# One 128-row block for the half blocks of gate and up, with its activations on partitions 64 to 127

### What does this kernel compute?

```python
HID = 704
def _qlinear(x, wq, scale):
    W = (wq.astype(jnp.float32) - 128.0) * scale[:, None]
    return jnp.einsum('bsd,hd->bsh', x, W)
gate = _silu(_qlinear(x, wq_gate, s_gate))     # 256 -> 704
up = _qlinear(x, wq_up, s_up)                  # 256 -> 704
ffn = _qlinear(gate * up, wq_down, s_down)     # 704 -> 256
...
x = x + ga * attention(h)
h = _layernorm(x, axis=-1) * (1 + cb) + sb
x = x + gb * ffn(h)
```

### What was edited?

The two half blocks (64 rows of gate, 64 rows of up) are put into one block of 128 columns of the weights: gate in columns 0 to 63, up in columns 64 to 127. There are 22 weight blocks in place of 24, in the preparing stage, in the scratch tensor and in the last stage. The last block's products land in one bank of PSUM; SiLU reads partitions 0 to 63 and writes 64 to 127, and the activations of this block and the matching rows of down are on partitions 64 to 127. Its down products contract over 64 rows. The order of the down products changes too: the full blocks of token groups 0 and 2, then the half blocks of 0 and 2, then all of 1 and of 3; both waits for the residual banks stand ahead of them. In the preparing stage four clears become one and the load of down becomes two.

```diff
+BLOCKS = [(n, a, b) for n in range(2) for a in range(DH) for b in range(HB - n)]
...
+PART = [slice(0, DH * HB * P), slice(DH * HB * P, len(BLOCKS) * P)]
...
+    def weights(n, a, hb):
+        at = P * BLOCKS.index((n, a, hb))
+        return slice(at, at + P)
...
+    def rows(hb):
+
+        return slice(P - HLAST, P) if hb == HB - 1 else slice(0, P)
...
-            e.activation(self.AH[:, hb, :], self.AF[:, hb, :], ACT.Copy).then_inc(self.act_high, 1)
+            e.activation(self.AH[self.rows(hb), hb, :], self.AF[self.rows(hb), hb, :], ACT.Copy).then_inc(self.act_high, 1)
...
-            e.activation(self.WTH[:, n, :, :], self.WTF[:, n, :, :], ACT.Copy).then_inc(self.w_high, 1)
+            e.activation(self.WTH[:, PART[n]], self.WTF[:, PART[n]], ACT.Copy).then_inc(self.w_high, 1)
...
-                e.activation(self.SG[:, hb % 2, :], self.ps[:, 2 + 2 * (hb % 2), :], ACT.Silu).then_inc(self.silu_done, 1)
+                gate = slice(0, HLAST) if hb == HB - 1 else slice(0, P)
+                e.activation(self.SG[self.rows(hb), hb % 2, :], self.ps[gate, 2 + 2 * (hb % 2), :], ACT.Silu).then_inc(self.silu_done, 1)
...
-                v.tensor_tensor(self.AF[:, hb, :], self.ps[:, 3 + 2 * (hb % 2), :], self.SG[:, hb % 2, :], ALU.mult).then_inc(self.act_ready, 1)
+                r, up = self.rows(hb), 2 + 2 * (hb % 2) + (hb < HB - 1)
+                v.tensor_tensor(self.AF[r, hb, :], self.ps[r, up, :], self.SG[r, hb % 2, :], ALU.mult).then_inc(self.act_ready, 1)
...
-                for n in range(2):
+                for n in range(2 if hb < HB - 1 else 1):
...
-            for k in range(2):
-                if c + 1 < NC:
-                    e.wait_ge(self.residual_added, 2 * (c + 1) + k + 1)
-                else:
-                    e.wait_ge(self.out_ready, 2 * (c - 1) + k + 1)
-                for m in range(2):
-                    b = 2 * k + m
-                    for hb in range(HB):
-                        if b == 0:
-                            e.wait_ge(self.act_low, HB * c + hb + 1)
-                        cols = slice(P * b, P * b + P)
-                        for n, (o, w) in enumerate(((self.AH, self.WDH), (self.AH, self.WDL), (self.AL, self.WDH))):
-                            last = t_.matmul(self.ps[:, 6 + k, D * m:D * m + D], o[:, hb, cols], w[:, hb, :],
-                                             start=(hb == 0 and n == 0), stop=(hb == HB - 1 and n == 2))
-                last.then_inc(self.down_ready, 1)
+            if c + 1 < NC:
+                e.wait_ge(self.residual_added, 2 * (c + 1) + 2)
+            else:
+                e.wait_ge(self.out_ready, 2 * (c - 1) + 2)
+            for b, blocks in ((0, range(HB - 1)), (2, range(HB - 1)), (0, [HB - 1]), (2, [HB - 1]), (1, range(HB)), (3, range(HB))):
+                k, m = divmod(b, 2)
+                cols = slice(P * b, P * b + P)
+                for hb in blocks:
+                    r = self.rows(hb)
+                    if b == 0:
+                        e.wait_ge(self.act_low, HB * c + hb + 1)
+                    for n, (o, w) in enumerate(((self.AH, self.WDH), (self.AH, self.WDL), (self.AL, self.WDH))):
+                        last = t_.matmul(self.ps[:, 6 + k, D * m:D * m + D], o[r, hb, cols], w[r, hb, :],
+                                         start=(hb == 0 and n == 0), stop=(hb == HB - 1 and n == 2))
+                if b % 2:
+                    last.then_inc(self.down_ready, 1)
...
-                e.dma_start(WTF[:, n, :, :].rearrange("p a h -> p (a h)"), ffn_d[:, n, :]).then_inc(weights_landed, 16)
+                e.dma_start(WTF[:, PART[n]], ffn_d[:, n, 0:PART[n].stop - PART[n].start]).then_inc(weights_landed, 16)
...
-                    e.wait_ge(ffn_cleared, 4)
+                    e.wait_ge(ffn_cleared, 1)
...
-                    e.dma_start(FI[2][:, :, 0:HID], wq_down_ffn.rearrange("(a p) n -> p a n", p=P)).then_inc(ffn_down_landed, 16)
+                    for there, here in ((slice(0, (HB - 1) * P), slice(0, (HB - 1) * P)), (slice(HB * P - HLAST, HB * P), slice((HB - 1) * P, HID))):
+                        e.dma_start(FI[2][:, :, there], wq_down_ffn[:, here].rearrange("(a p) n -> p a n", p=P)).then_inc(ffn_down_landed, 16)
...
-                        for b in range(HB):
+                        for b in range(HB - n):
                             v.tensor_scalar(FW[n][:, b, :], FI[n][:, b, :], ZERO_POINT, fsc[:, n, b:b + 1], ALU.subtract, ALU.mult).then_inc(ffn_dequant, 1)
```

More of the change, by code:

```diff
@@ L160, in __init__ @@
         self.ov = out.rearrange("a (t p) d -> p (a t) d", p=P)
+    @staticmethod
+    def weights(n, a, hb):
+        at = P * BLOCKS.index((n, a, hb))
+        return slice(at, at + P)
+    @staticmethod
+    def rows(hb):
+        return slice(P - HLAST, P) if hb == HB - 1 else slice(0, P)
     def nth(self, c, g):
@@ L304, in low_act @@
             e.wait_ge(self.act_high, HB * c + hb + 1)
-            v.tensor_tensor(self.AL[:, hb, :], self.AF[:, hb, :], self.AH[:, hb, :].bitcast(F32), ALU.subtract).then_inc(self.act_low, 1)
+            r = self.rows(hb)
+            v.tensor_tensor(self.AL[r, hb, :], self.AF[r, hb, :], self.AH[r, hb, :].bitcast(F32), ALU.subtract).then_inc(self.act_low, 1)
         for n in range(2):
             e.wait_ge(self.w_high, n + 1)
-            v.tensor_tensor(self.WTL[:, n, :, :], self.WTF[:, n, :, :], self.WTH[:, n, :, :].bitcast(F32), ALU.subtract).then_inc(self.w_low, 1)
+            v.tensor_tensor(self.WTL[:, PART[n]], self.WTF[:, PART[n]], self.WTH[:, PART[n]].bitcast(F32), ALU.subtract).then_inc(self.w_low, 1)
         add_and_measure(0)
@@ L395, in tensor @@
                         for a in range(DH):
-                            last = t_.matmul(self.ps[:, 2 + 2 * (hb % 2) + n, :], w[:, n, a, P * hb:P * hb + P], h[:, a, :],
+                            last = t_.matmul(self.ps[:, 2 + 2 * (hb % 2) + n, :], w[:, self.weights(n, a, hb)], h[:, a, :],
                                              start=(k == 0), stop=(k == 5))
@@ L482, in build @@
             WVH = sb(later, "wvo_hi", [P, PAIRS, D], F32R)
-            WTF, WTL = full_then_low("wt_lo", [P, 2, DH, HB * P])
+            WTF, WTL = full_then_low("wt_lo", [P, 2 * DH * HB * P])
             hH = sb(later, "hH", [P, DH, C], F32R)
@@ L487, in build @@
             OH = [sb(later, "out_hi_even", [P, PAIRS, C], F32R), OH_odd]
-            WTH = sb(later, "wt_hi", [P, 2, DH, HB * P], F32R)
+            WTH = sb(later, "wt_hi", [P, 2 * DH * HB * P], F32R)
             WDF, WDL = full_then_low("wdn_lo", [P, HB, D])
@@ L619, in build @@
             FTh = hT[:, :, :].rearrange("p a b -> p (a b)")
-            FT = [FTh[:, 0:DH * HB * P], FTh[:, DH * HB * P:2 * DH * HB * P], FTD[:, :]]
+            FT = [FTh[:, PART[0]], FTh[:, PART[1]], FTD[:, :]]
             rope_tmp = WR[:, :, :].rearrange("p g r -> p (g r)")[:, 0:TT * ROPE // 2].rearrange("p (k t r) -> p k t r", k=2, r=ROPE // 2)
@@ L699, in _ @@
                     e.dma_start(ropeN[:, :, :, :], rope_nat.rearrange("k (t p) r -> p k t r", p=P)).then_inc(rope_landed, 16)
-                    e.wait_ge(ffn_cleared, 4)
+                    e.wait_ge(ffn_cleared, 1)
                     for n, w in enumerate((wq_gate, wq_up_ffn)):
                         e.dma_start(FI[n][:, 0:HB - 1, :], w[0:(HB - 1) * P, :].rearrange("(b p) d -> p b d", p=P)).then_inc(ffn_landed, 16)
-                        e.dma_start(FI[n][0:HLAST, HB - 1, :], w[(HB - 1) * P:HID, :]).then_inc(ffn_landed, 16)
+                        e.dma_start(FI[0][HLAST * n:HLAST * n + HLAST, HB - 1, :], w[(HB - 1) * P:HID, :]).then_inc(ffn_landed, 16)
                     for k in range(2):
                         e.dma_start(RT[:, 0, k, :], rope_q[k, :, W * SETS[0][0]:W * SETS[0][0] + W]).then_inc(set_landed[0], 16)
-                    e.dma_start(FI[2][:, :, 0:HID], wq_down_ffn.rearrange("(a p) n -> p a n", p=P)).then_inc(ffn_down_landed, 16)
+                    for there, here in ((slice(0, (HB - 1) * P), slice(0, (HB - 1) * P)), (slice(HB * P - HLAST, HB * P), slice((HB - 1) * P, HID))):
+                        e.dma_start(FI[2][:, :, there], wq_down_ffn[:, here].rearrange("(a p) n -> p a n", p=P)).then_inc(ffn_down_landed, 16)
                     e.dma_start(WO[:, :, :], wo.rearrange("(a p) n -> p a n", p=P)).then_inc(wo_landed, 16)
@@ L727, in _ @@
                     for n in range(2):
-                        e.dma_start(ffn_d[:, n, :], FT[n]).then_inc(ffn_stored, 16)
+                        e.dma_start(ffn_d[:, n, 0:PART[n].stop - PART[n].start], FT[n]).then_inc(ffn_stored, 16)
                     swap_halves(e, 2)
@@ L750, in _ @@
                     e.memset(ones[:, :], 1.0)
[L751 to L754, removed]
+                    e.memset(FI[2][:, :, (HB - 1) * P:HB * P - HLAST], 0).then_inc(ffn_cleared, 1)
                     e.dma_start(qnw[:, :], q_norm_w.rearrange("(p a) -> p a", a=1)).then_inc(small_landed, 16)
@@ L759, in _ @@
```

(17 more changed lines are left out.)

### What did one profiled run look like?

One profiled execution on the slowest core, in us unless ns is written; L12 is line 12 of the kernel. 1 busy time (PEld: TensorE's weight loads), 2 busy tenths in 40 slices (PEclk: granted clock), 3 DMA queues, 4 the chain that ended last, 5 costly groups with the idle time before them and its releaser, 6 DMA issues.

```text
span 1082.5 us, 16667 instructions
## 1 busy us (share of the span) xinstructions
PE 1023.8 (95%) x5576; PEld 668.6 (62%) x5576; DVE 849.2 (78%) x1338; ACT 762.4 (70%) x1227; POOL 788.6 (73%) x454
## 2 busy tenths in 40 slices
PE   5969999999899999999999999999999898899998
PEld 4957655566455545655465655555555455788887
DVE  5768998798798888988998989898899893544343
ACT  2557887687787787888787888888788674453242
POOL 3242597989799988979999999999899776241300
PEclk9889999999999999999999999999999999899999
DMA  9552102110212120212021111121411016510000
GB/s 272 186 201 60 44 21 60 59 57 30 59 49 65 46 69 22 76 39 76 11 59 36 57 39 47 41 69 35 140 52 51 25 41 229 189 51 10 20 21 20
DMA packets 81477, 74.05 MB, mean 68 GB/s; under 512 B 21200, under 2 KB 69840, under 8 KB 81136
## 3 DMA queue, kind: packets, MB, share of 16 engines
q1 hardware_dynamic: 78448, 65.24, 19.7%
q0 software_dynamic: 1824, 5.91, 1.5%
q10 hardware_dynamic: 1120, 1.84, 0.5%
HBM read 40.71 MB, written 15.20 MB: 52 GB/s over the span
## 4 chain that ended last, share of the span: by engine, by line
PE 55%; POOL 16%; issue 7%; DVE 6%; DMA 4%; ACT 3%; SPq 1%; POOLq 0%; DVEq 0%; ACTq 0%
PE ps L1437 22%; PE ps L1474 14%; POOL acc L1668 12%; PE ps L396 6%; PE ps L416 3%; PE ps L339 3%; PE ps L1424 3%; POOL QL L593 2%; PE ps L1464 2%; PE ps L1453 2%; DVE ring L1526 1%; DMA Ls<-l_scratch 1%; DMA wt_lo_first<-ffn_scratch 1%; DVE top L1542 1%; ACT ring L1613 1%
## 5 line engine op out<-in xcount | busy, mean ns | idle before, releaser
L1668 POOL TENSOR_TENSOR acc<-acc,ring 128x1024 f32<-128x1024 f32 x203 | 487.2, 2400 | 33.0 <-ACT ring L1613 10.4
L1613 ACT ACTIVATE ring<-ring 128x1024 f32<-128x1024 f32 x272 | 288.2, 1062 | 94.6 <-DVE ring L1526 93.3
L1526 DVE TENSOR_TENSOR ring<-ring,ps 128x1024 f32<-128x1024 f32 x272 | 325.6, 1209 | 4.3 <-PE ps L1464 1.1
L1608 ACT ACTIVATE ring<-ps 128x512 f32<-128x512 f32 x544 | 295.1, 595 | 29.0 <-DVE top L1542 13.8
L1542 DVE TENSOR_TENSOR top<-ps,top 128x512 f32<-128x512 f32 x420 | 278.2, 687 | 32.7 <-PE ps L1437 21.3
L1474 PE MATMUL ps<-ring,KN 128*64 128x512 f32 x1088 | 266.7, 608 | 3.4 <-ACT Osb L1619 3.4
L1437 PE MATMUL ps<-QH,k_hi 128*128 128x512 f32 x544 | 240.2, 442 | 13.5 <-ACT ring L1608 11.6
L1437 PE MATMUL ps<-QL,k_hi 128*128 128x512 f32 x544 | 214.3, 394 | 0.0
L1437 PE MATMUL ps<-QH,k_lo 128*128 128x512 f32 x544 | 213.1, 392 | 0.0
L1437 PEld LDWEIGHTS ps<-QH,k_hi 128*128 128x128 f32 x544 | 102.6, 189 | 138.0 <-issue 75.2
L1474 PEld LDWEIGHTS ps<-ring,KN 128*64 128x64 f32 x1088 | 64.9, 136 | 114.7 <-issue 90.9
(11 more groups left out here) (197 smaller groups left out, 1294.7 us busy)
## 6 DMA issues: line engine op xcount, KB each, us to landing
XW<-XS SPq DMA_DIRECT2D x128, 64.0 KB, 1.9
Qf<-RS SPq DMA_DIRECT2D x128, 64.0 KB, 2.0
o_scratch<-Osb SPq DMA_DIRECT2D x32, 256.0 KB, 2.2
RB<-r_scratch SPq DMA_DIRECT2D x62, 128.0 KB, 2.9
outputs_first<-o_scratch SPq DMA_DIRECT2D x12, 512.0 KB, 6.8
RT<-in_rope_q_dram SPq DMA_DIRECT2D x15, 256.0 KB, 3.2
QS<-qt_scratch SPq DMA_DIRECT2D x14, 256.0 KB, 3.0
X<-in_L_attn_x_dram SPq DMA_DIRECT2D x4, 512.0 KB, 8.4
```

Source lines behind the costliest of these rows:

```text
L1526: v.tensor_tensor(piece, piece, ps[:, MB:MB + 2, :], ALU.subtract).then_inc(shifted, 1)
L1608: e.activation(ring[:, PLACE[n], o, :], ps[:, bank_of("score", n, o), :], ACT.Copy).then_inc(copied, 1)
L1613: e.activation(piece, piece, ACT.Exp, scale=SCALE).then_inc(probs_ready, 1)
L1668: e.tensor_tensor(a, before, ring[:, PLACE[m], :, :], ALU.add).then_inc(probs_summed, 1)
```

### How fast was the old version?

| what | value |
|---|---|
| time, median of 3 executions | 1080.93 us (1079.1 to 1084.91) |
| profiled execution: time, span | 1084.27 us, 1082.5 us |
| TensorE (PE) busy in the span | 1023.8 us, 95% |
| VectorE (DVE) busy | 849.2 us, 78% |
| ScalarE (ACT) busy | 762.4 us, 70% |
| GpSimd (POOL) busy | 788.6 us, 73% |
| window 950 to 1082.5 us, four stretches: PE busy | 32.71, 27.68, 32.86, 30.47 us of 35, 30, 33, 34.5 us |

### What happened to the run time?

Change in run time: -0.52%.

The changed kernel took 1077.58 us (median of 12 executions) against 1084.31 us for the kernel before in the same comparison (12 executions): the ratio is 0.9948, with a 95% interval of 0.9929 to 0.9967. The ratio is worked out from the single executions and is not the quotient of the two medians, which would be 0.9938; one of the changed kernel's twelve executions was in a slow state (1250.22 us at a mean granted clock of 0.753), and the ratio leaves it out. The changed kernel is faster, by about half a per cent.

What follows compares the result with a forecast made beforehand. TensorE was taken to bound the last stage; 5.5 us of matmuls, 3 of waits and 0.8 of weight load, less 1 for row changes, gave 8.3 us and 1072.6 us, said as 1073 us, 1069 to 1078 in 8 of 10 cases.

Steps and rivals of the forecast that it cites:

- The 24 matmuls fewer, 5.5 us: Last stage, gate and up: six of 72 matmuls fewer in each of four chunks, 0.227 us each, worth 5.5 us on TensorE's path.
- I count 3 us of the 5.4: Last stage, down products: of TensorE's 5.4 us waits for low activations, 3 us saved by group 2's 15 products standing ahead.
- I count 1 us: Last stage, down products: TensorE going between products over 128 and 64 rows six times a chunk costs 1 us in all.
- the 4.6 us named as the case in which a whole load comes to light: Last stage, down products: if each change between 128 and 64 rows showed a whole weight load of 192 ns, 4.6 us.
- The weight load, 0.8 us: Second weight load a sixth smaller, with ScalarE's copy of 1.49 us and VectorE's subtraction behind it: 0.8 us saved.
- The rival, half products that load and multiply without any overlap: Last stage: 48 half products without overlap add 16.8 us in place of 1, ending near 1088.5 us; slower given 0.04.

### Why was the prediction right in direction and wrong in its terms?

The main cause of the measured outcome is the new order of the down products, which puts 15 ready products of another token group ahead of the late half block. Put alone into the kernel before, it took 7.3 us off the last stage (136.69 to 129.42 us), and that kernel's device time ratio is 0.9945, against 0.9948 for the whole change. The merged weight block added 2.6 us of gain to that (129.42 to 126.83 us, with all down products over 128 rows), and the products over 64 rows took 3.9 us back (126.83 to 130.77 us). The sum is 5.9 us, about the 0.5% measured. What a part is worth depends on what it is added to: the merged block and its products over 64 rows in the old order made the stage 4.8 us longer (141.50 us) and the kernel 0.5% slower than before, and the new order then took 10.7 us off. The new order is the larger part either way. The merged block in the old order with full rows was not run.

Two terms of the prediction failed in size: 1 us for the changes between 128 and 64 rows, which measured 3.9 us, and 3 us of waits saved on top of all 24 matmuls, where 0.9 us was saved. A gain of 3.0 us from the clock, which it did not have, stood against them.

- **The 24 matmuls fewer, 5.5 us.** Right as work: the third chunk's gate and up take 15.26 us in place of 16.63 us, 1.4 us a chunk. But only the last two chunks kept it: between the two kernels with the new order and all down products over 128 rows, one without and one with the merged block, the last two chunks shrink by 2.55 us and the first two by 0.04 us. In those it turned into waits: a shorter last block lets TensorE come to the down products 1.4 us earlier, while the first chunk's last low part is ready 21.9 us after its first gate and up matmul without the merged block and 21.8 us with it. The waits rise from 1.7 to 4.5 us.
- **"I count 3 us of the 5.4" for the waits.** Wrong as a term for the whole change: they fell by 0.9 us, to 4.5 us. The order itself was worth more (5.4 to 1.7 us), and the merged block gave 2.8 us of that back. The step that failed was to add the whole gain of the matmuls to 3 us of waits: the prediction said that the fifth block's low part would still be late, and yet let both terms stand. In the first two chunks the last low parts are late because GpSimd subtracts at the same time: VectorE's two took 4.45 us there and 1.42 us in the last chunk; with GpSimd's work put behind them they took 0.69 us each, the last low part was ready after 19.6 us in place of 21.9, and the waits fell to 1.8 us.
- **"I count 1 us" for going between 128 and 64 rows.** This term was mis-sized, and it is the largest miss among the four terms, 2.9 us: with the rows made full the stage was 3.9 us shorter, nearly the 4.6 us named as the case in which a whole load comes to light. Each change costs about 0.19 us: 15 fewer changes, with as many products over 64 rows, shortened the stage by 2.84 us, and 32 more lengthened it by 6.20 us.
- **The weight load, 0.8 us.** It gave about 0.4 us. The prediction took the copy of 1.49 us on the chain for one that shrinks; it is that of the first part of the weights, which kept its size (1.50 us); VectorE's subtraction behind it is in none of the rows that the prediction names. The load's piece went from 13.42 to 13.33 us only, though the second part is a sixth smaller. From the copy's start to the first residual addition it was 4.94 us and is 4.67 us. In the profiled execution it was lost again in a VectorE instruction on 128x4 elements that took 1.15 us in place of 0.40 us.
- **Not in the prediction at all: the clock.** Behind waits of 2.1 us the kernel before ran 8.6 us at a mean granted clock of 0.80 in each of the first two chunks, and lost 1.5 us in each. With the new order the longest wait is 0.6 us alone and 1.5 us with the merged block, and the clock stays at 1.00. That is 3.0 of the 7.3 us of the order; another 3.7 us are waits. That the waits brought the clock down is read from the stretches and not shown apart; no run changed the clock without the waits. With the old order kept and the block merged, the clock fell to 0.82 and 0.62, the stage's waits were 8.0 us in all, and the kernel took 1090.13 us.
- **The rival, half products that load and multiply without any overlap, 16.8 us more and a slower kernel.** It did not happen. Within a row of products over 64 rows the starts are 0.12 us apart as between full ones; only the changes cost.
- **The level.** The forecast of 1073 us was 7.9 us below a base of 1080.93 us from three executions. In the comparison the kernel before had a median of 1084.31 us in 12, 3.4 us higher, and the changed one 1077.58 us. So of the 4.6 us between forecast and time 3.4 us are the base and 1.2 us the difference between the kernels.

In sum, 5.5 us of matmuls, 0.9 us of waits and 3.0 us of clock against 3.9 us of row changes make 5.5 us of the 5.9 us measured in the stage; the remaining 0.4 us was not assigned. That the forecast came within 5 us is partly luck: the waits fell short by 2.1 us and the row changes cost 2.9 us more than counted, and 3.0 us of clock, which the prediction did not have, made up for more than half of it.

### What carries over to other kernels?

What follows is drawn from this one kernel. Before shortening a block of matmuls, look at which chain of other engines the next products wait for: where that chain does not get shorter, the saved matmuls come back as a wait, and an order that puts ready products ahead of the late ones can be worth more than the matmuls. If products over fewer rows are needed, put them side by side, since each change of the row count cost 0.19 us here and the products themselves were no cheaper; or fill the rows with zeros, which made the shortest last stage of all (126.83 us). For a wait ahead of a long row of matmuls, look at the granted clock of the stretch behind it and charge what it costs too.

### What did the runs show of the hardware that was not expected?

- A change between products over 128 rows and over 64 rows (on partitions 64 to 127) costs TensorE about 0.19 us in either direction. Whether products over partitions 0 to 63 would cost the same, no run shows. A product over 64 rows is hardly shorter: behind another one over 64 rows its matmul takes 275 to 278 ns on average against 282 ns over 128 rows, its load 0.18 to 0.19 us, and the starts are 0.12 us apart for both.
- VectorE's subtraction of 64x512 elements takes as long as that of 128x512 (0.69 us), and took 2.79 us beside GpSimd's subtractions of 128x1024.
- The granted clock fell behind a short gap in otherwise dense matmuls: in the kernel before TensorE was busy for 2.89 of 5.10 us with a longest wait of 2.14 us, and the next 8.60 us ran at a mean granted clock of 0.80. In the changed kernel it was busy for 4.64 of 6.50 us with a longest wait of 1.51 us, and the next 6.10 us ran at 1.00. The same longest wait did not always cost the same: with the merged block in the old order, busy for 4.28 of 7.90 us in both chunks, it was 0.82 over 9.70 us in the first and 0.62 over 12.10 us in the second.
